# Far attention scores (queries 128 to 255) made once per head and turned during the recurrence, with reordered work lists

### What does this kernel compute?

```python
# B=32, T=256, H=256, heads NH=8 of HD=32, state S=64
xq = layernorm(x, g1, beta1); xc = layernorm(ctx, g1, beta1)
q = heads(xq @ Wq.T + bq); k, v = heads(xc @ Wk.T + bk), heads(xc @ Wv.T + bv)
attn = softmax(q @ k.T / sqrt(HD), axis=-1)
x1 = x + (attn @ v) @ W_o.T + b_o
U = (layernorm(x1, g2, beta2) @ W_in.T + b_in) @ Bmat
s = 0
for t in range(T):                      # the recurrence
    s = silu(s @ A.T) + U[:, t]; states[t] = s
out = x1 + states @ Cmat + program_probs.mean(axis=1) @ W_prog.T + b_prog
```

### Which lines change?

The four batches' queries 0 to 127 (`near`) keep the two-fold way. For queries 128 to 255 (`far`) the scores are made once, with queries on partitions; VectorE takes their maxima, ScalarE takes the exponential with the maximum as bias (one operation per head, 256 columns), and the result stays with queries on partitions. It is turned by 64 pairs of small matmuls (`far_pair`) in 64 steps of the recurrence, and copied back by VectorE in 16 copies (`keep_far`), before block 4 needs it. Batch 3's separate scores for block 0 go away. The scale 1/sqrt(HD) moves into the queries. The means of the program probabilities and the rows made from them move into steps 14 to 17 and two later ones of the recurrence; the value bias is added when the attention rows are turned, in place of two matmuls. All lists of TensorE, ScalarE, VectorE and GpSimd are in another order (near scores of all batches first, the far scores of batches 3 and 2 last), and VectorE copies more of the contexts, states, keys, queries and values out of PSUM.

```diff
...
+        singles = [("context", 0, 0), ("x", 0, 1), ("keys", 0, 0), ("queries", 0, 1), ("context", 1, 0), ("keys", 1, 1),
+                   ("x", 1, 0), ("turned", 0, 1), ("context", 2, 0), ("queries", 1, 1), ("x", 2, 0), ("keys", 2, 1),
+                   ("x", 3, 0), ("queries", 2, 1), ("context", 3, 0), ("queries", 3, 1), ("values", 3, 0), ("turned", 1, 1),
+                   ("keys", 3, 0), ("turned", 2, 1), ("values", 2, 0), ("values", 0, 1), ("turned", 3, 0), ("values", 1, 1),
+                   ("first values", 0, 0), ("setup", 0, 1), ("first turned", 0, 1)]
...
+        far_steps = [9, 10, 13, 18, 19, 20, 21, 22, 23, 24, 25, 32, 33, 34, 35, 40, 45, 46, 47, 48, 49, 50, 51, 52,
+                     55, 58, 59, 60, 61, 62, 64, 69, 74, 75, 76, 77, 78, 79, 80, 81, 84, 85, 88, 89, 90, 91, 92, 93,
+                     94, 95, 96, 101, 106, 107, 108, 109, 110, 111, 112, 113, 116, 117, 120, 121]
...
+            def exponentials(b, u):
+                act.wait_ge(logit_psum[u], 2 * nth("logits", b))
+                act.activation(probs_exp[:, b, 2 * NG * u:2 * NG * u + 2 * NG, :, 0:P].rearrange("p s c t -> p (s c) t"),
+                               unit_of("logits", b, u)[:].rearrange("p s (c t) -> p (s c) t", t=P),
+                               ACT.Exp).then_inc(near_exp[u], 1)
+            def far_exponentials(b, u):
+                act.wait_ge(far_max[u], nth("far", b))
+                for i in range(2 * NG):
+                    s = 2 * NG * u + i
+                    last = act.activation(probs_exp[:, b, s, :, P:T], unit_of("far", b, u)[:, i].rearrange("p (c t) -> p c t", t=P),
+                                          ACT.Exp, bias=neg_far[:, b, s:s + 1])
+                last.then_inc(far_exp[u], 1)
...
             context(0)
+            states(0)
             keys(0)
+            queries(0)
             context(1)
             keys(1)
+            keep_maxima(0)
+            far_exponentials(0, 0)
+            far_exponentials(0, 1)
+            exponentials(0, 0)
+            exponentials(0, 1)
+            states(3)
+            queries(2)
+            far_exponentials(1, 0)
+            far_exponentials(1, 1)
+            keys(3)
+            exponentials(1, 0)
+            exponentials(1, 1)
+            keep_values(2)
+            keep_values(0)
+            exponentials(2, 0)
+            keep_maxima(3)
+            exponentials(2, 1)
             keep_values(1)
+            exponentials(3, 0)
+            exponentials(3, 1)
+            far_exponentials(3, 0)
+            far_exponentials(3, 1)
+            far_exponentials(2, 0)
+            far_exponentials(2, 1)
+            act.activation(table_seed[:, 0:1], table_seed[:, 1:2], ACT.Silu)
...
+            dve.wait_ge(vecs_in, 16)
+            dve.tensor_scalar(bq_scaled[:], bq, SCALE, None, ALU.mult).then_inc(q_bias, 1)
...
+            def far_maximum(b, u):
+                dve.wait_ge(far_psum[u], 2 * nth("far", b))
+                dve.tensor_reduce(neg_far[:, b, 2 * NG * u:2 * NG * u + 2 * NG], unit_of("far", b, u)[:],
+                                  AX.X, ALU.max, negate=True).then_inc(far_max[u], 1)
...
+            def keep_far(n):
+                half, h = divmod(n, NH)
+                at = (0, P + S)[half]
+                dve.wait_ge(far_turned, B * NJ * (n + 1))
+                dve.tensor_copy(probs_exp[:, :, slot(h), :, at:at + S], far_bank[n % 2]).then_inc(far_done, 1)
...
+            context_statistics(0)
+            state_statistics(0)
+            normalise(c_in, 0, 2, c_rstd[0], c_normed[0])
+            normalise(x_in, 0, 0, x_rstd[0], x_normed[0])
+            context_statistics(1)
+            state_statistics(1)
+            state_statistics(2)
+            context_statistics(2)
+            context_statistics(3)
+            state_statistics(3)
+            near_maximum(0, 0)
+            near_maximum(0, 1)
+            states(1)
+            far_maximum(0, 0)
+            context(2)
+            far_maximum(0, 1)
+            queries(1)
+            states(2)
+            keys(2)
+            near_maximum(1, 0)
+            near_maximum(1, 1)
+            context(3)
+            far_maximum(1, 0)
+            far_maximum(1, 1)
+            queries(3)
+            keep_values(3)
+            keep_maxima(1)
+            near_maximum(2, 0)
+            near_maximum(2, 1)
+            keep_maxima(2)
+            near_maximum(3, 0)
+            near_maximum(3, 1)
+            far_maximum(3, 0)
+            far_maximum(3, 1)
+            divide_first()
+            setup_input()
+            far_maximum(2, 0)
+            keep_turned(0)
+            far_maximum(2, 1)
+            row_sums(0)
+            setup_shift()
+            norm_rows(0)
+            keep_norm_turned(0)
             make_input(0)
             divide(1)
+            keep_turned(1)
+            row_sums(1)
+            keep_far(0)
+            norm_rows(1)
+            keep_program()
+            keep_far(1)
+            keep_norm_turned(1)
+            make_input(1)
+            keep_mod()
+            keep_far(2)
...
+            def scores(what, b):
+                pe.wait_ge(k_done[b], 1)
+                pe.wait_ge(q_done[b], 1)
+                take_units(what, b)
+                first, done = {"near": (0, near_psum), "far": (P, far_psum)}[what]
                 for g in range(NG):
                     for j in range(NJ):
+                        prod = pe.matmul(unit_of(what, b, j // 2)[:, NG * (j % 2) + g],
+                                         qT[b][head_rows(j), g, first:first + P], kT[b][head_rows(j), g],
+                                         start=True, stop=True, tile_position=(HD * j, 0))
                         if g == NG - 1:
+                            prod.then_inc(done[j // 2], 1)
...
+                        cols = slice(P * c, P * c + P)
+                        for j in range(NJ):
+                            pe.matmul(unit_of("logits", b, j // 2)[:, NG * (j % 2) + g, cols],
+                                      kT[b][head_rows(j), g, cols], qT[b][head_rows(j), g, 0:P],
+                                      start=True, stop=False, tile_position=(HD * j, 0))
+                        for j in range(NJ):
+                            prod = pe.matmul(unit_of("logits", b, j // 2)[:, NG * (j % 2) + g, cols],
+                                             ones_r[head_rows(j)], neg_maxT[head_rows(j), b, g],
+                                             start=False, stop=True, tile_position=(HD * j, 0))
+                            if g == NG - 1 and c == NC - 1:
+                                prod.then_inc(logit_psum[j // 2], 1)
...
             x_transposed(0)
             keys(0)
             queries(0)
             context_transposed(1)
+            scores("near", 0)
             keys(1)
             x_transposed(1)
+            scores("far", 0)
+            maxima(0)
+            context_transposed(2)
             queries(1)
+            x_transposed(2)
+            logits(0)
+            keys(2)
+            x_transposed(3)
+            scores("near", 1)
+            queries(2)
+            context_transposed(3)
+            scores("far", 1)
+            queries(3)
+            project_values(3)
+            maxima(1)
+            scores("near", 2)
+            keys(3)
+            logits(1)
+            maxima(2)
+            project_values(2)
+            scores("near", 3)
+            project_values(0)
+            logits(2)
+            maxima(3)
             project_values(1)
+            logits(3)
+            first_values(0, 0)
+            first_values(0, 1)
+            first_values(1, 0)
+            first_values(1, 1)
+            scores("far", 3)
+            first_values(2, 0)
+            first_values(2, 1)
+            first_values(3, 0)
+            first_values(3, 1)
+            setup_input()
+            scores("far", 2)
+            setup_shift()
             out_transposed()
             for part in range(4):
                 first_project(part)
             two_batches(1, 0, range(0, 4))
             keep_clock_before(2)
             first_norm_transposed()
             scan_input(0, 1)
...
+            def far_pair(t):
+                n = far_steps.index(t)
+                half, h, b = n // (NH * B), n // B % NH, n % B
+                if n == 0:
+                    pe.wait_ge(later_o_done, 1)
+                if b == 0:
+                    wait(pe, far_done, n // B - 1)
+                for c in range(NC):
+                    for i in range(NJ):
+                        prod = pe.matmul(far_bank[n // B % 2][HD * i:HD * i + HD, b, c],
+                                         probs_exp[:, b, slot(h), c, P + HD * i:P + HD * i + HD], ident[:, S * half:S * half + S],
+                                         start=True, stop=True, tile_position=(0, HD * i))
+                        if c == NC - 1:
+                            prod.then_inc(far_turned, 1)
...
```

(217 more changed lines are left out.)

481 lines of the change are left out of this document (156 added, 325 removed).

### Where does the old version spend its time?

The page is one execution under the profiler, slowest core; times in us unless marked ns, Lnnn a source line. Parts: engine busy times, 40 slices in busy tenths (PEclk is TensorE's granted clock), DMA queues, the critical chain, the costliest instruction groups (busy, mean ns, idle before and its releaser), DMA issues.

```text
span 207.7 us, 8209 instructions; the slowest of 8 cores (204.0 to 207.7 us)
## 1 busy us (share of the span) xinstructions
PE 196.7 (95%) x3746; PEld 123.1 (59%) x3746; DVE 66.8 (32%) x179; ACT 79.6 (38%) x319; POOL 36.3 (17%) x45
## 2 busy tenths in 40 slices
PE   7599999999999889999999999999999999999992
PEld 7477778777777556566566556546547546343231
DVE  1665954542519512324224123114113112200000
ACT  2033387656561653333333333333333333333330
POOL 2239976000008200200201101100100200200000
PEclk9969999999999999999999999999999999999997
DMA  5999400000000000000001000000000001000000
GB/s 111 291 269 233 119 0 0 3 0 5 0 3 3 3 3 3 3 3 28 3 3 28 3 5 28 3 3 28 3 5 28 6 0 32 0 3 27 3 0 25
DMA packets 5682, 6.85 MB, mean 33 GB/s; under 512 B 464, under 2 KB 5136, under 8 KB 5648
## 3 DMA queue, kind: packets, MB, share of 16 engines
q1 hardware_dynamic: 5232, 5.81, 10.4%
q10 hardware_dynamic: 416, 0.52, 1.1%
HBM read 5.28 MB, written 1.05 MB: 30 GB/s over the span
## 4 chain that ended last, share of the span: by engine, by line
PE 90%; DMA 3%; DVE 3%; ACT 2%; issue 1%; DVEq 0%; ACTq 0%
PE unit L859 33%; PE unit L1073 12%; PE bank L808 6%; PE bank L682 4%; PE bank L872 4%; PE unit L896 4%; PE unit L733 4%; PE unit L714 4%; PE bank L692 4%; PE bank L700 4%; DMA c_in<-in_ctx 3%; PE unit L907 2%; PE bank L665 2%; PE bank L852 2%; PE bank L802 1%
## 5 line engine op out<-in xcount | busy, mean ns | idle before, releaser
L859 PE MATMUL unit<-packed 128*32 128x192 f32 (+3 forms) x510 | 111.5, 313 | 0.0
L451 ACT ACTIVATE yu<-unit 64x4 f32<-64x4 f32 x255 | 43.5, 170 | 84.8 <-PE unit L1073 84.8
L1073 PEld LDWEIGHTS unit<-yu,packed 128*32 128x32 f32 x1020 | 36.8, 108 | 58.9 <-ACT yu L451 50.2
L1073 PE MATMUL unit<-yu,packed 128*32 128x4 f32 x1020 | 59.2, 183 | 0.6 <-DVE yu L612 0.6
L859 PEld LDWEIGHTS unit<-packed 128*32 128x32 f32 x510 | 42.6, 110 | 0.0
L808 PE MATMUL bank<-v_aug,probs_exp 128*32 128x33 f32 x896 | 31.6, 202 | 0.0
L322 POOL TENSOR_TENSOR rstd<-rstd,minus_half 128x1 f32<-128x1 f32 x8 | 4.4, 552 | 97.7 <-DVE rstd L602 97.7
L487 DVE TENSOR_REDUCE neg_max<-unit 128x4 f32<-128x1024 f32 x16 | 19.0, 1221 | 3.5 <-PE unit L714 3.5
L808 PEld LDWEIGHTS bank<-v_aug,probs_exp 128*32 128x32 f32 x896 | 19.7, 110 | 0.4 <-issue 0.4
L376 ACT ACTIVATE probs_exp<-unit 128x1024 f32<-128x1024 f32 x16 | 15.8, 1022 | 4.8 <-PE unit L737 4.8
L896 PE MATMUL unit<-packed,oT 128*32 128x128 f32 x224 | 12.3, 281 | 0.0
(11 more groups left out here) (115 smaller groups left out, 202.0 us busy)
## 6 DMA issues: line engine op xcount, KB each, us to landing
c_in<-in_ctx SPq DMA_DIRECT2D x4, 256.0 KB, 8.6
resid<-in_x SPq DMA_DIRECT2D x4, 256.0 KB, 9.5
out<-out_sb SPq DMA_DIRECT2D x8, 128.0 KB
x_in<-in_x SPq DMA_DIRECT2D x3, 256.0 KB, 8.8
packed<-in_pack SPq DMA_DIRECT2D x1, 736.0 KB, 10.7
wkv<-in_wkvT SPq DMA_DIRECT2D x1, 512.0 KB, 8.3
x_in<-in_x ACTq DMA_DIRECT2D x1, 256.0 KB, 6.3
wq<-in_wqT ACTq DMA_DIRECT2D x1, 256.0 KB, 7.4
```

The source lines that it names most:

```text
L451: act.activation(yu[0:S, t // TO, :, t % TO], z_bank, ACT.Silu).then_inc(y_ready, 1)
L859: pe.matmul(clock_bank[:, 0:columns], aT2[:, 0:HD], woT[:, 0, 0:columns], start=True, stop=True, tile_position=(0, P - HD))
L1073: z = pe.matmul(z_bank[HD * i:HD * i + HD], aT2[:, HD * i:HD * i + HD], yu[:, (t - 1) // TO, :, (t - 1) % TO], start=True, stop=True, tile ...
```

### How fast was the old version?

| | |
|---|---|
| timed, median of 3 (lowest to highest) | 210.91 us (210.46 to 211.81) |
| profiled execution, slowest core | span 207.7 us (cores 204.0 to 207.7) |
| TensorE busy | 196.7 us (95%) |
| ScalarE, VectorE, GpSimd busy | 79.6, 66.8, 36.3 us |
| first Silu of the recurrence starts | 75.1 us |
| last Silu of the recurrence starts | 202.6 us |

### Did it help?

The changed kernel took 216.38 us (median of 4, 215.57 to 217.21) beside 210.69 us for the kernel before on the same chip: ratio 1.027, 95% interval 1.021 to 1.032. It is slower by 5.7 us. One of the four runs was in a slower state of the chip (one die at a lower clock), and the ratio leaves it out. Its profiled execution has a span of 213.8 us, against 207.7.

What follows compares the result with a forecast made beforehand. The recurrence of matmul and Silu was taken to set the end and keep its length, so the gain was an earlier first step: 210.9 - 7.5 + 0.5, about 203.9 us; predicted 203.5 us, range 199.5 to 208.

Steps and rivals of the forecast that it cites:

- The front stage gets shorter by 9.0 us of TensorE work: Before the recurrence: logit sets 4.3, turnings of maxima 1.6, batch 3's scores 0.99, program means 1.04, bias and program rows 1.06 us go.
- about 2 were allowed: Front stage: about 2 us given back for VectorE's wait for small vectors, its added copies, and units held by far exponentials.
- A step holds eight more small matmuls: In 64 recurrence steps: four values matmuls of 33 columns take 0.24 us, the displaced 192-column filler 0.49, so steps hold.
- 0.5 us for waits on VectorE's copies back: In the recurrence: 0.5 us added in all for waits on the copies back to VectorE.
- The way to a slower kernel: Recurrence: far pairs keep TensorE less busy, clock falls, 64 steps take 0.70 us, 13 us more, 216 us; slower 0.05.

### Why the prediction missed: faster was forecast, slower was measured

The forecast was 203.5 us (199.5 to 208), a gain of about 7; the kernel took 216.4 us, 5.7 us more than before.

**The main cause.** TensorE ran out of instructions. With the change, 13 steps of the recurrence between its 20th and its 122nd are 0.9 to 2.0 us long instead of 0.50, 12.5 us more than regular steps together. In the middle of a group of 16 weight loads TensorE stands still for 1.25 us with nothing to wait for. From the end of one such gap to the end of the next the trace has 256 instructions or a multiple of that, to within one weight load, the number that fills a 16 KB block, and each gap ends 1.3 to 1.5 us after such a block has landed. The proof is a pair of kernels: with each group of eight small matmuls made four of double the columns (same columns in all, same copies and waits; half of the weight loads, and the second half of the keys is not turned) the time fell from 216.4 to 204.6 us, and with four matmuls of 4 columns added to each group, which restores the count and feeds nothing, it was 218.5 us, with twelve gaps at the same weight loads as in the full change. The kernel before, given eight tiny matmuls in the same 64 steps, went from 211 to 226 us.

**The front stage gets shorter by 9.0 us of TensorE work, and 7.5 us of that reach the first step.** The result is right to the tenth, the first Silu went from 75.1 to 67.6 us, but the terms are not. TensorE's busy time before the first Silu fell by 8.0 us, not 9.0 (68.2 to 60.2), and its idle time grew by 0.5 us (6.9 to 7.4), where about 2 were allowed; 9.0 less 2 would also be 7.0. And 7.5 us is the slowest core against the slowest; core by core the gain is 2.7 to 7.8 us. The four cores of the kernel before that had 3.4 us at half clock between 9 and 15 us started the recurrence at 74.0 to 75.1 us, the other four at 71.4 to 72.0; after the change seven of eight had such a stretch, and all started at 66.8 to 69.3. So the tenth is luck. In detail: VectorE's first statistics, now behind the load of the small vectors, began at 6.53 instead of 6.49 us, so that wait cost next to nothing. The far exponentials, 3.03 us per batch in eight pieces, stood in the tail beside the second norm, and the recurrence's function table was loaded at 64.1 us, before the first step needed it. ScalarE timeline of the kernel after:

```profile
61.09 3.03 ACT L440 ACTIVATE probs_exp<-unit,neg_far 128x256 f32<-128x256 f32 x8 [1.13 <-DVE neg_far L524]
64.13 1.28 ACT L475 ACT_TABLE_LOAD   x1
...
67.56 0.17 ACT L479 ACTIVATE yu<-unit 64x4 f32<-64x4 f32 x1 [1.94 <-PE unit L1215]
```

**A step holds eight more small matmuls because they take less of the array than the filler they displace.** This is the step that failed. It was true of the array: with a pair in them, steps between two gaps still take 0.50 us. But I priced a step by columns and latency and never counted instructions. An fp32 matmul is four of them in the trace, two weight loads and two matmuls; the page before had this, with 1,020 of each for the 510 matmuls of the steps. A step of the kernel before with values beside it has 2 + 4 + 1 matmuls, 28 instructions; with a pair in place of the filler it has 2 + 4 + 8, 56. By the distances of the gaps a block of 16 KB holds 256 instructions; at one block per 3.7 us that is about 35 in 0.502 us. A streak of 56 drains what is there and then waits. It is a ceiling, not a price: four tiny matmuls added in the same 64 steps of the kernel before cost 2 us, eight cost 15, and two in each of the 255 steps, as many in all as eight in 64, nothing that the times show.

The Trainium skill, "Runtime: NRT & Kernel Launch", section "Instruction fetch mechanics", has each engine's instructions refilled in 16 KiB blocks of 256, fetched ahead while the last block runs; the 16 KB packets and the distance of 256 instructions between gaps agree. It also says that fetching stays hidden, since an engine issues more slowly than blocks are filled. Here the measurement differs: TensorE with quarter-array matmuls issues faster, and 12.5 us of it were not hidden.

**0.5 us for waits on VectorE's copies back.** Right in size, by another wait: the ninth interval of the recurrence is 1.01 us, as the first pair waits for the first divide of the later blocks. The copies back, as a rival explanation of the loss, cost 0.7 us at most: with all of them left in place and half of the instructions in each pair the recurrence took 128.7 us, 1.2 us more than before, with the wait for the divide in it.

**The way to a slower kernel was a falling clock.** The end was foreseen at 216 us, near what came, but by the wrong mechanism: in the slowest core's profile the granted clock is full from the first step to the last, and of the other seven cores one had 3.4 us at half clock. The number is a coincidence. The forecast itself was stated as 203.5 us where its terms add up to 203.9; that changes nothing of the above.

### What carries over to other kernels?

When work is put beside a latency-bound chain on TensorE, count instructions per interval as well as columns: here about 35 per half microsecond was what could be sustained, with an fp32 matmul counting as four. The mark in a profile is idle time put down to "issue", in the middle of a group with no semaphore, with 16 KB packets of the instruction queue at even distances, and gaps that end 128 weight loads apart or a multiple of it. The remedy is fewer and longer instructions at the same array width (four of 128 columns for eight of 64, 12 us here, in a kernel that left half of the turning out) or the same number spread over more steps; wider weights were none here: two full matmuls for the eight took the kernel from 216.4 to 228.8 us.

### What was not expected of the hardware?

- The block rate: back to back, one 16 KB block of instructions per 3.7 us, though its own packet takes only 0.9 to 1.4 us. The rest lies around it: 1.3 to 1.5 us from its landing to the first instruction behind a gap, and 1.0 to 1.6 us from there to the start of the next packet. That the next block is asked for only when this one comes into use would explain it, but wasn't tried.
- Full weight loads are dearer than four quarter loads: four of 128x128 held TensorE for 0.52 us, sixteen of 128x32 for 0.29 us, for the same weights.
- The clock's price in this recurrence: at 0.50 to 0.52 granted, that is the level of 1.2 GHz, an interval without a pair was 0.75 us instead of 0.50. The kernel with halved pairs and four tiny matmuls added to each fell to it for the first steps of the recurrence, the kernel before with eight tiny matmuls added in 64 steps from 108.6 to 111 us, behind a stretch with long gaps, and the kernel with two full matmuls per pair from 132 to 138.7 us. What brings it about wasn't tried.
- Left open: whether a form of the full change with half of the instructions fits. The kernel with four matmuls per pair, at 204.6 us, leaves half of the turning out, and in the order of the change the turned queries are needed from step 74 on.
